# A graph network kernel on one core: index loads on two queues, targets mapped while the order test is out, unit counts moved into the rounds

## The chip, the cores and the metric

The kernel runs on one core of one Trainium2 chip. The metric is the device time of one execution in microseconds, as the median of several runs; less is better.

## What is computed

The reference is four graph layers over 3125 nodes with 128 features and 53125 edges (25000 random pairs in both directions and one loop for each node, sorted by target `dst`). Each layer is a layer norm and an activation, then a convolution whose result is added to `x`:

```python
agg = segment_sum(x[src], dst)                              # layer 0, then two linear maps and a norm over the nodes
alpha = softmax of q[row] . k[col] over the edges of a target   # layer 1: 8 heads, then a feed-forward block
agg = segment_sum(h[src] * dinv[src] * dinv[dst], dst)      # layer 2
agg = segment_sum(relu(x[src] + edge_attr), dst)            # layer 3
```

The indices `src` and `dst` are inputs of the run. The kernel has to read them, to see whether they are sorted, and to make from them the tables by which the work is steered.

## The kernel before

Nodes lie in 25 windows of 125, padded to 128 rows. Edges lie in 416 tiles of 128 (the last overlaps the one before). A *step* of the first table is a pair of an edge tile and a group of 4 target nodes; 1216 such steps are worked off in 152 *rounds* of 8 (`PER`). In round r VectorE makes two one-hot matrices (`onehots_of`, lines 1294 and 1295), TensorE multiplies them 8 times into PSUM (line 2154), ScalarE copies a running sum of the adjacency counts to a stage (line 1828), and SP stores it to memory (line 618). TensorE waits in round r for the copy of round r-1 (`selection_copied`), VectorE for the matmuls of round r-3 (`selected`), ScalarE in round r for the store of round r-3. Beside the rounds each engine does other work at numbers of r that are written out by hand (`beside_round`). From the stored sums VectorE later builds adjacency blocks (lines 555 to 559) and TensorE multiplies them (line 2132). Then come attention with gathers by GpSimd (line 773), the third layer (line 2321) and the fourth with gathers again (line 788). Each engine runs its own instruction list in order; semaphores order the engines among each other. `step(...)` counts an instruction of VectorE up, and `settle()` waits for all so counted.

The change touches the opening, all that is ahead of round 0:

- SP, `load_indices` (lines 491 to 501, called at 565): the tables `dstI` and `srcI`, two large loads, then six small ones behind the wait for GpSimd's clearing. Then `nextI`, which is `dst` shifted by one (568, 569), `x` behind the wait for `x_cleared` (572), and 38 loads of weights, rows and columns (573 to 586). All go out on the one queue.
- GpSimd makes 20 constants (`consts`, lines 738 to 763), reads the flag at 840, and maps `srcI` to padded windows afterwards (`windows_of`, 847).
- VectorE clears part of `x` (940), waits for all `consts` (941), clears three more tiles, waits for all ten index loads (945), and makes the order test: `falls` (948, 949), their sum (951), a matmul on TensorE (1998), and the copy of the result to `unsorted` (955). It reads it into a register (958) and branches (1016 to 1019); with sorted edges the branch does nothing. Then it maps `dstI` (`windows_of`, `padded`), counts for each group of nodes the tiles that end before it (`before4`, 1033, in four blocks of tiles), and makes the f16 tables `hi16`, `src16`, `lo16` (1036 to 1046).
- TensorE sums `before4` over tiles for each share of the groups (2002, 7 shares by 4 blocks) and as a row for the units (2006, 2 halves by 4 blocks).
- VectorE takes the shares (1048), makes `from16` (`groups_reached`, 1065), then `units_ended` (1050 to 1060), which gives `sums_row` and the semaphore `sums_known`. TensorE waits for it ahead of `groups_of_steps(0)` (2013); so does SP ahead of the first store (615). `sums_row` itself is read in `load_sums` (602), in `load_window(0)` first.
- `steps_selected` (1069 to 1077), `table_of_steps` on TensorE (2020 to 2027, three tables) and `piece_tabled` (1079 to 1100) end the first of four pieces: `fine_idx` and `fine_src`, from which the one-hots are made. The pieces 1 to 3 are made beside the rounds, from r = 2, 8 and 13 on (`AFTER_PIECE`), and `piece_tabled` of them comes 9 rounds later.

## Time and profile before

| | us |
|---|---|
| median of 3 runs | 1918.67 (1917.67 to 1919.44) |
| the profiled execution | 1922.28 |
| its span in the profile | 1920.7 |
| busy: TensorE, VectorE, GpSimd, ScalarE | 1457.2, 1378.3, 839.1, 658.5 |
| granted clock of TensorE, mean | 0.86 |

All times in the rows below count from the span's start. The rows of the order in time have: start, duration, engine, line, operation, tiles, how many, and in brackets how long the engine had been idle and who ended that. Consecutive instructions of one group are merged into one row. PE is TensorE, DVE VectorE, ACT ScalarE, POOL GpSimd, and SPq is the sequencer of SP as it issues loads and stores.

### The profile page before, as it was taken

The numbers are of one execution on the slowest core, as the hardware profiler recorded it, in microseconds if no ns is written. First come the engines' busy times: TensorE is split into PE (matmuls) and PEld (weight loads), VectorE is DVE, ScalarE is ACT, GpSimd is POOL, SyncE is SP. The second block draws the span as 40 slices with busy tenths as digits, with TensorE's granted clock in tenths as the row PEclk, the third lists the DMA queues.
The fourth block names the chain that finished last, engine by engine and source line by source line (L and its number), as shares of the span: only waits on it lengthen the run. The fifth ranks groups of instructions, "written<-read, shape, count | busy, mean of one in ns | idle before, by whom it ended". The sixth has DMA issues, their size and how long they took to land. (4 is left out here: it accounts for less than half of the span.)

```text
span 1920.7 us, 38901 instructions
## 1 busy us (share of the span) xinstructions
PE 1457.2 (76%) x10431; PEld 1310.6 (68%) x10432; DVE 1378.3 (72%) x3042; ACT 658.5 (34%) x1444; POOL 839.1 (44%) x889
## 2 busy tenths in 40 slices
PE   4765999997566666666666558699889888988885
PEld 2444888895455655555555436699888888888884
DVE  6896788866676777676767475877777777777763
ACT  0354333325355565555556245200011111111112
POOL 2000000000777777777777201000077777777771
PEclk9855899998678787877787669799999999999997
DMA  3222555541445454445443010144344444444441
GB/s 97 82 85 103 168 168 170 162 149 45 129 126 131 133 131 131 132 130 132 130 128 99 10 59 1 39 138 138 98 125 122 123 113 118 120 117 119 115 114 46
DMA packets 197283, 215.12 MB, mean 112 GB/s; under 512 B 36516, under 2 KB 176790, under 8 KB 197174
## 3 DMA queue, kind: packets, MB, share of 16 engines
q1 hardware_dynamic: 163734, 130.79, 23.2%
q0 software_dynamic: 33440, 82.96, 16.1%
q8 instruction: 58, 0.95, 0.2%
q14 instruction: 51, 0.42, 0.1%
HBM read 175.31 MB, written 38.32 MB: 111 GB/s over the span
## 5 line engine op out<-in xcount | busy, mean ns | idle before, releaser
L788 POOL DMA_INDIRECT gath<-h_rows,idx_stage x385 | 374.2, 972 | 332.3 <-DMA h_rows<-h 215.2
L773 POOL DMA_INDIRECT gath<-qv_rows,idx_stage x220 | 214.2, 974 | 427.8 <-DMA qv_rows<-qkv 361.1
L2332 PE MATMUL ps<-h,scratch 128*128 128x128 f32 x2750 | 321.6, 277 | 4.3 <-DVE scratch L1699 3.9
L2332 PEld LDWEIGHTS ps<-h,scratch 128*128 128x128 f32 x2750 | 316.6, 194 | 5.4 <-DVE scratch L1699 4.8
L1699 DVE TENSOR_TENSOR scratch<-score,ps 128x3200 f32<-128x3200 f32 x55 | 191.7, 3487 | 78.6 <-PE ps L2347 75.4
L773 POOL DMA_INDIRECT scratch<-qv_rows,idx_stage x220 | 212.9, 968 | 67.0 <-issue 64.9
L1828 ACT ACTIVATE qkv<-ps 128x800 uint16 x152 | 127.2, 837 | 229.3 <-PE ps L2154 229.2
L1928 ACT ACTIVATE gath<-gath 128x512 f32<-128x512 f32 x110 | 69.0, 630 | 396.5 <-DVE gath L1723 396.4
L2209 PE MATMUL ps<-qkv,hT 128*128 x880 | 158.9, 340 | 24.9 <-DVE hT L1394 18.0
L2347 PE MATMUL ps<-onehot,gath 128*128 128x128 f32 x880 | 122.7, 288 | 62.3 <-DVE onehot L915 40.8
L2209 PEld LDWEIGHTS ps<-qkv,hT 128*128 128x128 f32 x880 | 149.7, 254 | 29.2 <-issue 28.9
L1249 DVE TENSOR_TENSOR onehot<-iota,score 128x1024 f16<-128x1024 f16 (+1 forms) x254 | 151.5, 637 | 20.5 <-PE ps L2154 18.9
L2132 PE MATMUL ps<-h,qkv 128*128 128x129 f32 x1250 | 161.8, 281 | 0.0
L1439 DVE TENSOR_TENSOR scratch<-ps,scratch 128x144 f32 x440 | 131.7, 299 | 41.8 <-issue 24.8
L2347 PEld LDWEIGHTS ps<-onehot,gath 128*128 128x128 f32 x880 | 107.8, 196 | 70.8 <-issue 70.2
L2132 PEld LDWEIGHTS ps<-h,qkv 128*128 128x128 f32 x1250 | 148.6, 193 | 0.5 <-DVE qkv L559 0.3
L2154 PE MATMUL ps<-onehot 128*128 128x100 f16 x816 | 110.5, 237 | 45.5 <-ACT qkv L1828 23.6
L2321 PE MATMUL ps<-scratch,qkv 128*128 128x128 f32 x1250 | 143.7, 275 | 0.0
L2321 PEld LDWEIGHTS ps<-scratch,qkv 128*128 128x128 f32 x1250 | 141.6, 192 | 0.0
L1877 ACT ACTIVATE onehot<-iota_node,score 128x128 f32<-128x128 f32 x440 | 140.1, 390 | 1.9
L2244 PE MATMUL ps<-scratch,onehot 128*128 128x144 f32 x440 | 95.4, 379 | 51.8 <-DVE scratch L1439 51.5
L2154 PEld LDWEIGHTS ps<-onehot 128*128 128x128 f16 x816 | 79.4, 102 | 79.0 <-issue 58.8
(329 smaller groups left out, 2251.5 us busy)
## 6 DMA issues: line engine op xcount, KB each, us to landing
gath<-sums_rows SPq DMA_DIRECT2D x200, 200.0 KB, 2.9
sums_rows<-qkv SPq DMA_DIRECT2D x152, 200.0 KB, 1.9
gath<-in_edge_attr SPq DMA_DIRECT2D x440, 64.0 KB
score<-dst_rows SPq DMA_DIRECT2D x110, 128.0 KB
gath<-h_rows,idx_stage POOLq DMA_INDIRECT x385
gath<-qv_rows,idx_stage POOLq DMA_INDIRECT x220
scratch<-qv_rows,idx_stage POOLq DMA_INDIRECT x220
score<-edge_src SPq DMA_DIRECT2D x55, 64.0 KB, 3.0
```

The source lines that it names most:

```text
L773: pool.indirect_dma_start(of_group(j)[:, u, :], None, qv_rows[:, :], bass.IndirectOffsetOnAxis(ap=idx_stage[:, j // RING, i:i + 1], axis=0 ...
L788: pool.indirect_dma_start(gath[:, i, 0:width], None, table[:, :], bass.IndirectOffsetOnAxis(ap=idx_stage[:, j // RING, i:i + 1], axis=0)). ...
L1249: return v.tensor_tensor(dst.rearrange("p (u j k) -> p u j k", u=PER, k=2), iota16[:, 0:n].rearrange("p (j k) -> p j k", k=2).unsqueeze(1) ...
L1439: v.tensor_tensor(to, ps[:, c0:c0 + SW], to, ALU.add).then_inc(sem("a_added"), 1)
L1699: v.tensor_tensor(sel_home[home].rearrange("p (b e) -> p b e", b=NW), row.unsqueeze(1).to_broadcast([P, NW, P]), node_of_ps.unsqueeze(2).t ...
L1877: i = a.activation(onehot[:, jj % RING, u * P:(u + 1) * P], iota_node[:, :], ACT.Abs, bias=dloc_in[:, bass.DynSlice(g * U + u, 1)], scale= ...
L2132: i = pe.matmul(ps[:, at:at + D + 1], adj[w % 2][:, b * P:(b + 1) * P], h_one[:, b, :], start=b == 0, stop=b == NW - 1)
L2154: i = pe.matmul(ps[:, bass.DynSlice(at, GW)], lanes16[r % PAIRS][:, u * P:(u + 1) * P], places16[r % PAIRS][:, u * GW:(u + 1) * GW], start ...
L2209: i = pe.matmul(ps[:, j % 2 * BANK + u * D:j % 2 * BANK + (u + 1) * D], onehotT[:, j % 2, u * P:(u + 1) * P], qkv[:, bass.DynSlice(at[u] * ...
L2321: i = pe.matmul(ps[:, w * P:(w + 1) * P], adj[w % 2][:, b * P:(b + 1) * P], w3(bufA)[:, b, :], start=b == 0, stop=b == NW - 1)
L2332: i = pe.matmul(ps[:, B7:B7 + D], sel_home[home][:, b * P:(b + 1) * P], h[:, b, :], start=b == 0, stop=b == NW - 1)
L2347: i = pe.matmul(acc[:, bass.DynSlice(at[u], P)], gath[:, j % RING * U + u, D:2 * D], onehot[:, j % RING, u * P:(u + 1) * P], start=False, ...
```

## The change

- `load_indices` becomes `load_table`, for one table. SP loads `nextI` and then `dstI`; `srcI` is loaded by the queue of ScalarE, with a semaphore of its own, `sources_in`.
- VectorE waits for `consts` later, after the mapping of `dst`; it clears `x` after the three smaller tiles. TensorE waits for the first two of `consts` in place of all.
- VectorE runs `windows_of` for `dstI` between the end of the order test and the copy of its result, and `padded` behind that copy, all ahead of the branch. With unsorted edges both are done again. GpSimd maps `srcI` ahead of its own look at the flag.
- `before4` is added up over its four blocks by three instructions of VectorE, so that TensorE has 7 matmuls in place of 28 and 2 in place of 8.
- The unit counts move: the matmuls (`count_units`) into round 0, `units_ended` into round 1. `groups_of_steps(0)` no longer waits for `sums_known`, `groups_of_steps(1)` does, and SP waits for it in `load_window(0)`.
- The copy of the source column to `fine_src` moves from VectorE to ScalarE (`sources_tabled`), for piece 0 ahead of the rounds and for the pieces 1 to 3 at r = 10, 16 and 21. VectorE waits for it ahead of rounds 0, 38, 76 and 114, TensorE ahead of reusing the bank.
- The semaphore `ends_cleared` is merged into `a_cleared` (not shown in the diff).

```diff
@@ -488,28 +488,26 @@
-def load_indices(eng, dst_in, src_in, done, cleared=None):
+def load_table(eng, src_ap, table, done, cleared=None):
     full = (NCH - 1) * P
-    for src_ap, table in ((dst_in, dstI), (src_in, srcI)):
-        eng.dma_start(table[:, 0:NCH - 1, :], src_ap[0:full * P].rearrange("(c p j) -> p c j", p=P, j=P)).then_inc(done, 16)
+    eng.dma_start(table[:, 0:NCH - 1, :], src_ap[0:full * P].rearrange("(c p j) -> p c j", p=P, j=P)).then_inc(done, 16)
...
         eng.wait_ge(cleared, 2)
-    for src_ap, table in ((dst_in, dstI), (src_in, srcI)):
-        eng.dma_start(table[0:LASTCH, NCH - 1, :], src_ap[full * P:(full + LASTCH) * P].rearrange("(p j) -> p j", j=P)).then_inc(done, 16)
-        eng.dma_start(table[LASTCH:LASTCH + 1, NCH - 1, :], src_ap[LAST_ROW:N_EDGES].rearrange("(p j) -> p j", j=P)).then_inc(done, 16)
-        eng.dma_start(table[0:1, NCH, :], src_ap[LAST_ROW:N_EDGES].rearrange("(p j) -> p j", j=P)).then_inc(done, 16)
+    eng.dma_start(table[0:LASTCH, NCH - 1, :], src_ap[full * P:(full + LASTCH) * P].rearrange("(p j) -> p j", j=P)).then_inc(done, 16)
+    eng.dma_start(table[LASTCH:LASTCH + 1, NCH - 1, :], src_ap[LAST_ROW:N_EDGES].rearrange("(p j) -> p j", j=P)).then_inc(done, 16)
+    eng.dma_start(table[0:1, NCH, :], src_ap[LAST_ROW:N_EDGES].rearrange("(p j) -> p j", j=P)).then_inc(done, 16)
...
-def windows_of(eng, ids, of_window, done):
+def windows_of(eng, ids, of_window, done, base=0):
     eng.tensor_scalar(of_window, ids[:, 0:NCH, :], 1.0 / WN, -(WN // 2) / WN, ALU.mult, ALU.add).then_inc(done, 1)
-    eng.wait_ge(done, 1)
+    eng.wait_ge(done, base + 1)
...
-INDEX_LOADS = 16 * 8
-FIRST_LOADS = INDEX_LOADS + 16 * 2
+TABLE_LOADS = 16 * 4
+FIRST_LOADS = TABLE_LOADS + 16 * 2
@@ -562,11 +560,10 @@
-    load_indices(sp, t['dst'], t['src'], sem("indices_in"), sem("cleared"))
     full = (NCH - 1) * P
...
     sp.dma_start(nextI[0:LASTCH, NCH - 1, :], t['dst'][full * P + 1:(full + LASTCH) * P + 1].rearrange("(p j) -> p j", j=P)).then_inc(sem("indices_in"), 16)
+    load_table(sp, t['dst'], dstI, sem("indices_in"), sem("cleared"))
@@ -607,12 +604,13 @@
+        if w == 0:
+            sp.wait_ge(sem("sums_known"), 1)
...
-    sp.wait_ge(sem("sums_known"), 1)
@@ -833,7 +831,13 @@
         sort_tiles(pool, 0, permute)
-        load_indices(pool, dst_sorted.rearrange("n a -> (n a)"), src_sorted.rearrange("n a -> (n a)"), sem("indices_again"))
+        load_table(pool, dst_sorted.rearrange("n a -> (n a)"), dstI, sem("indices_again"))
+        load_table(pool, src_sorted.rearrange("n a -> (n a)"), srcI, sem("indices_again"))
+        pool.wait_ge(sem("indices_again"), 2 * TABLE_LOADS)
+        windows_of(pool, srcI, src_window, sem("src_windows"), 2)
+    pool.wait_ge(sem("sources_in"), TABLE_LOADS)
+    windows_of(pool, srcI, src_window, sem("src_windows"))
@@ -841,10 +845,7 @@
     with pool.Else():
-        pool.sem_inc(sem("indices_again"), INDEX_LOADS)
-    pool.wait_ge(sem("indices_again"), INDEX_LOADS)
-    windows_of(pool, srcI, src_window, sem("src_windows"))
+        pool.sem_inc(sem("src_windows"), 2)
@@ -937,11 +938,10 @@
-    v.memset(x[96:P, :, :], 0.0).then_inc(sem("x_cleared"), 1)
-    v.wait_ge(sem("consts"), CONSTS)
...
     step(v.memset(falls, 0.0))
+    v.memset(x[96:P, :, :], 0.0).then_inc(sem("x_cleared"), 1)
@@ -951,8 +951,18 @@
     v.sem_inc(sem("fine_by_vector"), 1)
+    tiled = slice(0, NCH)
+    def padded(ids, of_window):
+        step(v.scalar_tensor_tensor(ids[:, tiled, :], of_window, float(P - WN), ids[:, tiled, :], ALU.mult, ALU.add))
+        settle()
+    windows_of(v, dstI, dst_window, sem("dst_windows"))
...
     v.tensor_copy(unsorted[:, :], ps[0:1, 4 * BANK:4 * BANK + 1]).then_inc(sem("flag_ready"), 1)
+    v.wait_ge(sem("dst_windows"), 2)
+    padded(dstI, dst_window)
+    v.wait_ge(sem("consts"), CONSTS)
@@ -1015,26 +1025,28 @@
         sort_edges()
+        v.wait_ge(sem("indices_again"), 2 * TABLE_LOADS)
+        windows_of(v, dstI, dst_window, sem("dst_windows"), 2)
+        v.wait_ge(sem("dst_windows"), 4)
+        v.scalar_tensor_tensor(dstI[:, tiled, :], dst_window, float(P - WN), dstI[:, tiled, :], ALU.mult, ALU.add).then_inc(sem("dst_windows"), 1)
+        v.wait_ge(sem("dst_windows"), 5)
...
         v.sem_inc(sem("so_v"), 1)
-    v.wait_ge(sem("indices_again"), INDEX_LOADS)
-    tiled = slice(0, NCH)
-    def padded(ids, of_window, known):
-        v.wait_ge(known, 2)
-        step(v.scalar_tensor_tensor(ids[:, tiled, :], of_window, float(P - WN), ids[:, tiled, :], ALU.mult, ALU.add))
-        settle()
-    windows_of(v, dstI, dst_window, sem("dst_windows"))
-    padded(dstI, dst_window, sem("dst_windows"))
...
     settle()
+    step(v.tensor_tensor(before4[:, 0, :], before4[:, 0, :], before4[:, 1, :], ALU.add))
+    step(v.tensor_tensor(before4[0:LASTCH, 2, :], before4[0:LASTCH, 2, :], before4[0:LASTCH, 3, :], ALU.add))
+    settle()
+    step(v.tensor_tensor(before4[:, 0, :], before4[:, 0, :], before4[:, 2, :], ALU.add))
+    settle()
...
     step(v.tensor_copy(hi16, int_a))
-    padded(srcI, src_window, sem("src_windows"))
+    v.wait_ge(sem("src_windows"), 4)
+    padded(srcI, src_window)
@@ -1095,12 +1107,10 @@
                                     ps[:, 4 * BANK:4 * BANK + PS].unsqueeze(2).to_broadcast([P, PS, 2]), ALU.mult, ALU.add))
-        step(v.tensor_copy(fine_src[:, c, :], ps[:, 6 * BANK:6 * BANK + PS].unsqueeze(2).to_broadcast([P, PS, 2])))
...
     groups_reached(0)
-    units_ended()
@@ -1258,6 +1268,8 @@
+        if r == 1:
+            units_ended()
@@ -1291,6 +1303,8 @@
             v.wait_ge(sem("selected"), r + 1 - PAIRS)
+        if r * PER % PS == 0:
+            v.wait_ge(sem("sources_tabled"), r * PER // PS + 1)
@@ -1741,6 +1755,8 @@
 def _(a):
+    load_table(a, t['src'], srcI, sem("sources_in"), sem("cleared"))
@@ -1795,7 +1811,16 @@
+    def sources_tabled(p):
+        a.wait_ge(sem("fine_by_tensor"), 4 + 2 * p)
+        a.activation(fine_src[:, p * PS:(p + 1) * PS, :], ps[:, 6 * BANK:6 * BANK + PS].unsqueeze(2).to_broadcast([P, PS, 2]),
+                     ACT.Copy).then_inc(sem("sources_tabled"), 1)
+    sources_tabled(0)
     def beside_round(r):
+        for p, at in enumerate(AFTER_PIECE, 1):
+            if r == at + 8:
+                sources_tabled(p)
@@ -1992,24 +2017,24 @@
-    pe.wait_ge(sem("consts"), CONSTS)
+    pe.wait_ge(sem("consts"), 2)
...
     for q, (b0, _) in enumerate(SHARES):
-        for c, k in enumerate(CHUNKS[:NCH]):
-            i = pe.matmul(ps[0:SHARE, 5 * BANK + q:5 * BANK + q + 1], before4[0:k, c, b0:b0 + SHARE], ones16[0:k, 0:1], start=c == 0, stop=c == NCH - 1)
+        i = pe.matmul(ps[0:SHARE, 5 * BANK + q:5 * BANK + q + 1], before4[:, 0, b0:b0 + SHARE], ones16[:, 0:1], start=True, stop=True)
     i.then_inc(sem("fine_by_tensor"), 1)
-    for q in range(2):
-        for c, k in enumerate(CHUNKS[:NCH]):
-            i = pe.matmul(ps[0:1, (6 + q) * BANK:(6 + q) * BANK + GROUPS // 2], ones16[0:k, 0:1], before4[0:k, c, q * GROUPS // 2:(q + 1) * GROUPS // 2], start=c == 0, stop=c == NCH - 1)
-    i.then_inc(sem("units_counted"), 1)
+    def count_units():
+        for q in range(2):
+            i = pe.matmul(ps[0:1, (6 + q) * BANK:(6 + q) * BANK + GROUPS // 2], ones16[:, 0:1], before4[:, 0, q * GROUPS // 2:(q + 1) * GROUPS // 2], start=True, stop=True)
+        i.then_inc(sem("units_counted"), 1)
...
             pe.wait_ge(sem("fine_by_vector"), 3 + 2 * p)
-            if p == 0:
+            if p == 1:
@@ -2020,6 +2045,8 @@
             pe.wait_ge(sem("fine_by_vector"), 4 + 2 * p)
+        if which == 2 and p:
+            pe.wait_ge(sem("sources_tabled"), p)
@@ -2039,6 +2066,7 @@
         pe.wait_ge(sem("steps_by_vector"), 2)
+        pe.wait_ge(sem("sources_tabled"), PIECES)
@@ -2105,6 +2133,9 @@
     def beside_round(r):
+        if r == 0:
+            pe.wait_ge(sem("sources_tabled"), 1)
+            count_units()
```

## Rows read from the trace of the kernel before

**Rows 1.** Busy by stretch: us, PE, PEld, DVE, ACT, POOL, granted clock, DMA, GB/s.

```profile
198.00:200.00 2.00, 1.78 (x12) 1.62 (x13) 2.00 (x4) 0.44 (x1) 0.00 (x0) 0.50 0.27 102
...
204.00:206.00 2.00, 2.00 (x19) 1.74 (x19) 0.13 (x1) 0.54 (x1) 0.00 (x0) 1.00 0.88 243
```

**Rows 2.** The same view for GpSimd alone, one stretch of the attention.

```profile
700.00:740.00 40.00, 30.25 (x33) 0.85 0.52 135
```

**Rows 3.** VectorE in order of time, 0 to 40 us.

```profile
1.69 2.73 DVE L940 MEMSET x<- 32x3200 f32 x1 [1.56 <-PEq L2370]
8.29 0.12 DVE L942 MEMSET dloc<- 128x72 f32 x1 [3.87 <-POOL lane L763]
...
9.22 0.75 DVE L948 TENSOR_TENSOR scratch<-qkv,gath 128x384 f32<-128x384 int32 x2
...
10.20 0.82 DVE L951 TENSOR_REDUCE qkv<-scratch 128x1 f32<-128x640 f32 x1
...
12.87 0.74 DVE L507 TENSOR_SCALAR scratch<-qkv 128x512 f32<-128x512 int32 x1 [1.36 <-POOLq L844]
...
14.38 0.69 DVE L1025 SCALAR_TENSOR_TENSOR qkv<-scratch,qkv 128x512 int32<-128x512 f32 x1
...
15.79 1.44 DVE L1033 TENSOR_SCALAR hT<-scratch 128x806 f16<-128x806 f16 x4
...
21.42 0.17 DVE L1048 TENSOR_TENSOR scratch<-ps,scratch 115x7 f32<-115x7 f32 x1 [0.45 <-PE ps L2002]
21.62 1.55 DVE L1065 TENSOR_SCALAR hT<-scratch 115x304 f16<-115x304 f16 x7
24.43 0.32 DVE L1054 CAST scratch<-ps 1x50 int32<-1x50 f32 x2 [1.26 <-PE ps L2006]
...
34.90 0.78 DVE L1098 CAST score<-ps 128x608 f16<-128x608 f32 x1
35.83 2.87 DVE L1249 TENSOR_TENSOR onehot<-iota,score 128x1024 f16<-128x1024 f16 x5
38.62 0.56 DVE L1249 TENSOR_TENSOR qkv<-iota,score 128x800 f16<-128x800 f16 x1
```

**Rows 4.** TensorE in order of time, the opening and two rounds.

```profile
17.34 4.04 PE L2002 MATMUL ps<-ones,hT 128*115 128x1 f16 x28 [6.02 <-DVEq L1035]
...
25.64 1.93 PE L2016 MATMUL ps<-hT,ones 115*128 115x304 f16 x7 [1.25 <-DVE sums_row L1060]
29.53 3.77 PE L2025 MATMUL ps<-scratch,hT 128*128 128x304 f16 x12 [1.95 <-DVEq L1077]
37.25 1.13 PE L2154 MATMUL ps<-onehot 128*128 128x100 f16 x8 [3.95 <-DVE onehot L1249]
...
53.02 1.16 PE L2154 MATMUL ps<-onehot 128*128 128x100 f16 x8 [1.26 <-ACT qkv L1828]
...
83.83 1.15 PE L2154 MATMUL ps<-onehot 128*128 128x100 f16 x8 [1.92 <-DVE onehot L1249]
```

**Rows 5.** ScalarE in order of time.

```profile
38.49 1.28 ACT L1828 ACT_TABLE_LOAD   x1 [38.49 <-PE ps L2154]
39.79 0.84 ACT L1828 ACTIVATE qkv<-ps 128x800 uint16 x1
...
47.03 0.84 ACT L1828 ACTIVATE qkv<-ps 128x800 uint16 x1 [1.71 <-PE ps L2154]
...
156.43 0.53 ACT L1807 ACTIVATE score<-ps 128x440 f32<-128x440 f32 x1
```

**Rows 6.** GpSimd and SP in order of time; last the landing of line 618's stores.

```profile
13.41 1.99 POOL L509 TENSOR_SCALAR scratch<-scratch 128x512 f32<-128x512 f32 x1
...
4.42 0.33 SPq L569 DMA_DIRECT2D gath<-in_dst  x1
...
33.78 2.12 SPq L586 DMA_DIRECT2D cols<-in_L_gnn_bf  x4
...
DMA to landing us min/median/max: 1.9/1.9/4.7
```

4 lines of the change are left out of this document (2 added, 2 removed).

## The prediction

> **What bounds the kernel now.** I read the granted clock by stretches first, then the opening engine by engine in order of time, then the rounds. The stretches show which shift survives. From about 198 us TensorE works without a gap and its clock goes from 0.50 to 1.00 [rows 1]; in the two gather stages GpSimd issues one gather after another (33 in 40 us) [rows 2]. Nothing in these stages waits for a time of day: each starts when its predecessor ends. So a microsecond saved ahead of them should be saved at the end, if the 152 rounds (r = 0 at 37.25 [rows 4]) start earlier and keep their pace.
>
> The opening is one chain through VectorE [rows 3]. The vector engine clears x until 4.42, then waits 3.87 for `consts` (20 of them, by GpSimd), until 8.29. Three small memsets follow, the order test from 9.22 to 11.02, TensorE's answer and the copy of the flag until 11.51, 1.36 idle to read it and branch, then from 12.87 the mapping of dst to padded windows and before4 until 17.23. TensorE sums before4 in 28 matmuls until 21.38 [rows 4], which keeps VectorE 0.45. Then come the unit counts, for which `groups_of_steps(0)` is held until 25.64. The one-hots start at 35.83 [rows 3], round 0 at 37.25. The first copy of ScalarE needs a table load: 38.49 to 39.77, copy at 39.79 [rows 5].
>
> After that TensorE, ScalarE and TensorE again set the pace: from the copy of round 0 to that of round 3 (47.03) it is 2.41 a round [rows 5]. The exception that matters is round 18: at 83.83 TensorE had waited 1.92 for VectorE [rows 4], 0.66 more than the 1.26 that it waits in rounds bound by the copy, as the one at 53.02 [rows 4].
>
> **Part 1, start.** The wait for consts moves behind the target mapping, and the x memset (2.73) behind the small ones. The three small ones took 0.9 (8.29 to 9.22) [rows 3], so VectorE, starting at 1.69, ends the x memset at about 5.25. The loads it needs are now six on SP in place of ten, of which the tenth went out at 4.42 [rows 6]; at that pace the sixth goes at about 3.0. The four of src go out on ScalarE's queue. Landing is unseen for these. From below: 1.9 after the issue, the least of the sums stores [rows 6], so 4.9, in time. From above: the last load of before was issued at 4.42 and VectorE was not held at 9.22, so landing took at most 4.8; that gives 7.8, a cost of 2.6. I take 4.9, since 4.8 is only what the row allows, and the least landing was met by 200 KB, as large as the largest here. The test starts at 5.35 in place of 9.22: **minus 3.87**.
>
> **Part 2, test and mapping.** Before: reduce end 11.02 to the end of mapping 15.07, hence 4.05 (0.49 for TensorE and the copy, 1.36 flag and branch, 1.51 for `windows_of`, 0.69 for `padded` [rows 3]). After: `windows_of` 1.51 covers the trip to TensorE, the copy and `padded` follow (0.9), then the flag, which nothing covers now, 1.3 (if the mapping had covered it, it would be 0; at most 1.36). Sum 3.70: **minus 0.35**. The consts wait stands at about 9.5, GpSimd's last constant at 8.3 [rows 3]: covered by 1.2.
> GpSimd now maps src ahead of the flag; its longest step there took 1.99 [rows 6]. It would end about 11, and with its own flag read 12.2. VectorE asks for it only at 15: covered by 3.
>
> **Part 3, before4 summed.** Three additions of 806 f16 columns. None is in the trace. The f16 tensor-tensor of 800 columns took 0.56 [rows 3], and a tensor-scalar of 806 about 0.36 per step (1.44 for four) [rows 3]; so 1.1 to 1.8 with the waits between, and I take the upper, as the operation is the same: **plus 1.75**. In return TensorE does 7 matmuls in place of 28 (4.04 / 28 x 7 = 1.0), beside the source work: its 0.45 goes, **minus 0.45**.
>
> **Part 4, unit counts out.** `groups_reached(0)` ended at 23.17 (21.62 plus 1.55 [rows 3]); TensorE began at 25.64 [rows 4]. Now 0.1 after: **minus 2.37**. The counts come back in round 0 on TensorE (2 matmuls, 0.8, beside ScalarE's copy) and in round 1 on VectorE (1.1, from 24.43 [rows 3] to about 25.5). That is about when VectorE's lead is smallest: its selectors for round 3 are ready at 38.5 and TensorE wants them at 38.5. Cost **0.07**, up to 0.5 if the counts land late.
>
> **Part 5, source copy to ScalarE.** The last copy of VectorE (0.78, start 34.90 [rows 3]) leaves; ready would be 34.99. But ScalarE begins when the tables are there (29.53 plus 3.77 [rows 4]), must load its table (1.28) and copy 608 columns: 0.53 for 440 and 0.84 for 800 [rows 5] give 0.67. It ends 35.3 on the old clock, so the one-hots start at 35.4 and not 35.83: **minus 0.45**. The load then no longer stands at 38.49: **minus 1.30**. Were the load to run ahead of the wait, 0.35 more. In pieces 1 to 3 the same copy lies in ScalarE's idle time between two round copies (1.71 at 47.03 [rows 5]), and VectorE is 0.7 lighter; this pays only at round 18: **minus 0.65**.
>
> **Sum**: -3.87 - 0.35 + 1.75 - 0.45 - 2.37 + 0.07 - 0.45 - 1.30 - 0.65 = **-7.6**. The profiled execution took 1922.28 (span 1920.7 plus 1.6 around it) and would take 1914.6. The median of the three runs is 3.6 lower, 1918.67, and I take the same microseconds off it: **1911.0**.
>
> SP no longer waits for `sums_known` before the first store. It is busy with weights until 35.9 [rows 6], some 0.3 later now as x starts later. The store of round 0, ready at 33.6, so goes out at 36.4 and lands at 38.3 by 1.9; ScalarE's fourth copy (47.03 before [rows 5], 40.0 now) needs it. Covered by 1.7.
>
> **At one place the Trainium skill speaks against the change.** The load took 1.28 and the copy began 0.02 after it [rows 5]. ScalarE: Activation LUTs, What ACT_TABLE_LOAD costs, puts 1283 ns on the load, which agrees, and 1380 ns of drain besides, which this row does not show on an idle engine.
>
> **Rivals.**
> A. The index loads land late (up to 7.8). VectorE's start slips 1.15 to 2.6: total -5 or so, **1913.7**. For it: the loads now go out while three large ones share the engines. Against: less is ahead of the last one than before. Chance 0.10.
> B. SP's backlog: the store of round 0 takes the longest landing seen, 4.7 [rows 6], so 41.1 and not 40.0: **1912.2**. Chance 0.06.
> C. GpSimd is slowed beside VectorE. Its second mapping step took 1.99 while VectorE did both of its own in 1.51 [rows 3, 6]. If the 2.9 us of constants from 5.35 to 8.29 stretch by three, consts come at about 14.5 and VectorE waits 5: gain 2.6, **1916.0**, no change to speak of. Against: the constants of before were made while VectorE cleared x, with no sign of a slowdown. Chance 0.08.
> D. Slower: the clock. In the stage that TensorE fills, 12 matmuls fit 2 us at 0.50 and 19 at 1.00 [rows 1]. If the clock rose 30 us later after the shift it would cost about 30 x (1 - 12/19) = 11, net +3.5 to 4: **1922.6**; it decides from 21 us on. Against: it rose some 4 us after the gaps ended, and that follows the work. Chance 0.04. TensorE: Matmul & The Clock Gate, What's actually happening, says that activity releases the throttle; by that the rise moves with the shift.
> E. The drain after the table load is paid where the copy now stands, and the old place had been free of it by luck: 1.4 later, **1912.4**. The page named above would give this. Chance 0.03.
>
> **How the numbers follow.** Forecast 0.69 at 1911.0, rivals 0.10, 0.06, 0.08, 0.04, 0.03. Its favourable ends: additions 0.5 cheaper, load 0.35 ahead, 0.8 of scatter (the runs lie 1.8 apart), 0.8 for gathers falling in other places: 1908.5. Its unfavourable ends, with B, E and the milder half of A: 1914.5. The range 1908.5 to 1914.5 leaves out C, D and the late half of A, 0.17. A measurement tells about 0.2%, 3.8 us, from no change. Faster: 0.69 + 0.06 + 0.03 + 0.07 of A = 0.85. Same: 0.08 + 0.03 of A = 0.11. Slower 0.04.
>
> **What would show it.** The order test (tensor-tensor on dstI and nextI) starts at 5.3 (A: 6.5 or later, idle put down to a DMA). int_a's shift at 10.8, not held by consts (C). Between before4's last compare and hi16 three additions of 0.5 to 0.6. The first groups matmul starts within 0.2 of VectorE's seventh from16. The table load at 28.0 and the source copy directly behind (E: 1.4 later). Round 0's matmuls at 31.5, its copy at 32.7, round 3's copy at 40.0, round 18's matmuls 7.6 earlier than 83.83, and the clock's rise near 195. If the shift at round 30 is 7.6 but less at the end, my claim that the later stages only follow is the wrong step.

## The result and the profile after

| | before | after |
|---|---|---|
| median beside each other, 20 runs of each | 1920.68 (1916.42 to 1924.70) | 1917.18 (1911.58 to 1921.03) |
| the profiled execution | 1922.28 | 1915.45 |
| its span | 1920.7 | 1913.9 |

The two medians lie 3.5 us apart. The ratio, which is taken over all these runs, is 0.9975, with an interval from 0.9967 to 0.9984: the kernel is faster by 4.8 us (3.1 to 6.3), where 7.6 were forecast. The time itself, 1917.18, lies above the range (1908.5 to 1914.5) and 6.2 above the forecast of 1911.0. Two microseconds of that are the starting point, since the median of before was 1918.67 in the three runs that the prediction started from and 1920.68 over all twenty; the other 4.1 are what the medians gained less than the forecast.

The opening of the changed kernel, VectorE in order of time (start, us, engine, line, operation, tiles, count, and in brackets the idle time before and what ended it):

```profile
2.59 2.73 DVE L944 MEMSET x<- 32x3200 f32 x1 [0.72 <-DVE scratch L943]
8.02 1.17 DVE L948 TENSOR_TENSOR scratch<-qkv,gath 128x384 f32<-128x384 int32 x2 [2.70 <-DMA qkv<-in_dst]
...
9.42 0.82 DVE L951 TENSOR_REDUCE qkv<-scratch 128x1 f32<-128x640 f32 x1
10.40 0.43 DVE L505 TENSOR_SCALAR scratch<-qkv 128x512 f32<-128x512 int32 x1 [0.16 <-DVE qkv L951]
...
11.61 0.69 DVE L957 SCALAR_TENSOR_TENSOR qkv<-scratch,qkv 128x512 int32<-128x512 f32 x1
...
31.44 0.79 DVE L1108 SCALAR_TENSOR_TENSOR score<-scratch,ps 128x608 f16<-128x608 f32 x1
32.37 2.27 DVE L1259 TENSOR_TENSOR onehot<-iota,score 128x1024 f16<-128x1024 f16 x4
35.69 0.31 DVE L1066 CAST scratch<-ps 1x50 int32<-1x50 f32 x2 [1.06 <-PE ps L2031]
```

These answer to [rows 3]. The test starts at 8.02 and not at the forecast 5.35, and what holds it for 2.70 is a load of `dst`. The first one-hots start at 32.37 (35.83 before), and the unit counts come back at 35.69, in round 1.

TensorE, in the same columns ([rows 4] have 28 matmuls of 4.04 us for the shares, and the groups at 25.64):

```profile
17.45 0.86 PE L2026 MATMUL ps<-ones,hT 128*115 128x1 f16 x7 [6.90 <-DVEq L1046]
22.86 1.96 PE L2041 MATMUL ps<-hT,ones 115*128 115x304 f16 x7 [4.55 <-DVEq L1079]
26.77 3.77 PE L2052 MATMUL ps<-scratch,hT 128*128 128x304 f16 x12 [1.95 <-DVEq L1089]
33.79 1.11 PE L2185 MATMUL ps<-onehot 128*128 128x100 f16 x8 [3.25 <-DVE onehot L1259]
34.83 0.83 PE L2031 MATMUL ps<-hT,ones 128*1 128x400 f16 x2
...
113.66 1.16 PE L2185 MATMUL ps<-qkv,onehot 128*128 128x100 f16 x8 [0.77 <-DVE qkv L1259]
```

The groups begin at 22.86, 0.12 behind VectorE's `from16`, and the count matmuls stand in round 0. The last row is round 32, of which more below.

ScalarE. The table load now stands at 2.72, behind its four loads of `src` and not in front of the copy of round 0, where [rows 5] have it:

```profile
2.42 0.27 ACTq L499 DMA_DIRECT2D qkv<-in_src  x1
2.72 1.28 ACT L1816 ACT_TABLE_LOAD   x1 [2.72 <-issue]
30.57 0.68 ACT L1816 ACTIVATE score<-ps 128x608 f16<-128x608 f32 x1 [26.57 <-PE ps L2052]
35.03 0.84 ACT L1853 ACTIVATE qkv<-ps 128x800 uint16 x1 [3.78 <-PE ps L2185]
```

Busy time by stretches (us, PE, PEld, DVE, ACT, POOL, granted clock, DMA share, GB/s), where the throttle ends:

```profile
192.00:194.00 2.00, 2.00 (x12) 1.88 (x12) 2.00 (x3) 0.84 (x1) 0.00 (x0) 0.50 0.27 102
194.00:196.00 2.00, 2.00 (x17) 1.93 (x16) 1.79 (x3) 0.00 (x0) 0.00 (x0) 0.55 0.44 122
196.00:198.00 2.00, 2.00 (x22) 1.81 (x18) 1.18 (x2) 0.84 (x1) 0.00 (x0) 1.00 0.95 265
```

These answer to [rows 1]. There the clock was still at 0.50 from 198 to 200 and TensorE had gaps; here the gaps end at 192 and the clock is at 1.00 from 196 on. The rise came earlier together with the work.

**Where the time went.** I put marks into each trace: the start of the order test, of the first one-hots, of ScalarE's copies of rounds 0, 18 and 60 and of the last one (round 151), and the span. In us:

```
                      test  one-hots  round 0  round 18  round 60  round 151   span   ratio [95%]
before                9.22   35.83    39.79    85.16    189.62    415.09    1920.7
before again          9.23   35.85    39.80    85.18    189.66    415.23    1920.4  0.9999 [0.9990, 1.0007]
after                 8.02   32.37    35.03    79.58    183.15    407.22    1913.9  0.9975 [0.9967, 0.9984]
after again           7.87   32.22    34.90    79.38    182.71    407.21    1909.6  0.9971 [0.9959, 0.9983]
tails split           5.96   30.19    32.88    77.64    181.50    406.58    1912.6  0.9950 [0.9932, 0.9968]
src on SP             6.03   30.27    32.96    77.53    181.14    404.92    1908.1  0.9945 [0.9928, 0.9961]
dst mapped behind     8.11   32.62    35.29    79.90    183.56    408.04    1913.2  0.9962 [0.9947, 0.9976]
units back            7.94   33.51    36.22    80.85    184.59    409.43    1916.6  0.9968 [0.9957, 0.9978]
additions in the idle 7.79   31.04    33.72    78.30    182.12    406.67    1911.2  0.9958 [0.9942, 0.9975]
before + ACT copy     9.22   35.13    37.81    82.44    186.75    410.85    1914.2  0.9983 [0.9974, 0.9992]
flag read beside      8.02   31.77    34.45    79.15    182.78    407.10    1910.2  0.9959 [0.9944, 0.9975]
combination           5.73   28.04    30.70    76.10    179.79    403.63    1907.2  0.9945 [0.9931, 0.9958]
combination again     6.13   28.55    31.20    76.65    180.29    404.04    1910.2  0.9956 [0.9941, 0.9970]
columns later         5.94   28.25    30.93    75.80    180.25    403.96    1910.8  0.9943 [0.9927, 0.9958]
```

At the one-hots the change is 3.46 ahead, at round 0 4.76, at round 18 5.58, and at the last copy 7.87. Two things in this table matter for all that follows. The marks of one kernel agree within 0.6 us between two traces as far as round 151 (before and before again within 0.2). Behind it they don't: from the last copy to the end of the span the two traces of the changed kernel took 1506.7 and 1502.4. So a step of the opening is read from the marks, and a single span or median can't carry a difference of 2 us.

### The profile page after: what moved, and what is told of

It reads as the page before. It is cut to its first block and busy times, and to the rows that moved or that the text cites. A ratio compares the mean times of both kernels' runs of the same rounds, so it can differ in the third digit from the quotient of the medians.

```text
span 1913.9 us, 38855 instructions
## 1 busy us (share of the span) xinstructions
PE 1449.2 (76%) x10404; PEld 1304.6 (68%) x10405; DVE 1376.9 (72%) x3041; ACT 660.7 (35%) x1448; POOL 840.2 (44%) x889
## 5 line engine op out<-in xcount | busy, mean ns | idle before, releaser
L2363 PE MATMUL ps<-h,scratch 128*128 128x128 f32 x2750 | 325.8, 280 | 4.3 <-DVE scratch L1713 3.9
L2363 PEld LDWEIGHTS ps<-h,scratch 128*128 128x128 f32 x2750 | 321.0, 197 | 5.6 <-DVE scratch L1713 4.8
L2275 PE MATMUL ps<-scratch,onehot 128*128 128x144 f32 x440 | 90.7, 366 | 46.5 <-DVE scratch L1453 46.5
```

What stands on the lines that cost most here:

```text
L2363: i = pe.matmul(ps[:, B7:B7 + D], sel_home[home][:, b * P:(b + 1) * P], h[:, b, :], start=b == 0, stop=b == NW - 1)
```

## The experiments

### Which load holds the order test

> The changed kernel, with each load of 31 rows (the tails of nextI, dstI and srcI) cut into one of 16 and one of 15 rows. In the changed kernel the order test waits 2.70 us for the last index load and starts at 8.02, while from 4.5 to 7 us the DMA share is 0.07, one engine in sixteen. Theory 1, the rows of a 31-row load go through one DMA engine one after another: the low stretch goes, the test starts at 5.5 to 6.3, the one-hots at about 30.4 instead of 32.37, the first round's copy near 33.1 instead of 35.03. Theory 2, the loads land late because of their number, the two queues or a fixed time behind the issue: two loads more on the queue, so the test starts at 8.0 to 8.8 and the one-hots at 32.4 or later. The total moves by what the one-hots move, less than a single time can show.

```diff
@@ load_table @@
-eng.dma_start(table[0:LASTCH, NCH - 1, :], src_ap[full * P:(full + LASTCH) * P]...)
+for a_, b_ in ((0, 16), (16, LASTCH)):
+    eng.dma_start(table[a_:b_, NCH - 1, :], src_ap[(full + a_) * P:(full + b_) * P]...)
@@ SP, nextI @@
-sp.dma_start(nextI[0:LASTCH, NCH - 1, :], t['dst'][full * P + 1:(full + LASTCH) * P + 1]...)
+for a_, b_ in ((0, 16), (16, LASTCH)):
+    sp.dma_start(nextI[a_:b_, NCH - 1, :], t['dst'][(full + a_) * P + 1:(full + b_) * P + 1]...)
```

In the changed kernel the test waits although almost nothing is being moved any more. Its transfers by stretches of 1 us:

```profile
3.00:4.00 1.00, 0.98 (x3) 0.07 (x1) 1.00 (x1) 1.00 (x1) 1.00 (x1) 1.00 1.10 308
4.00:5.00 1.00, 0.00 (x0) 0.00 (x0) 1.00 (x1) 0.01 (x1) 1.00 (x2) 1.00 0.41 120
5.00:6.00 1.00, 0.00 (x0) 0.00 (x0) 0.31 (x1) 0.00 (x0) 1.00 (x3) 1.00 0.07 22
```

The columns are as above. A share of 0.07 from 5 to 6 is 1.1 engines of 16, at 22 GB/s. The tail of each table is a load of 31 rows of 512 bytes, and there are three of them, one of `nextI`, one of `dstI` and one of `srcI`. With each cut in 16 and 15 rows the test starts at 5.96. VectorE of that kernel:

```profile
2.59 2.73 DVE L946 MEMSET x<- 32x3200 f32 x1 [0.72 <-DVE scratch L945]
5.96 0.75 DVE L950 TENSOR_TENSOR scratch<-qkv,gath 128x384 f32<-128x384 int32 x2 [0.64 <-DMA qkv<-in_dst]
```

It starts 2.06 earlier for more loads, not fewer, and the one-hots are 2.18 earlier. Theory 2 of the expectation is out: the test waited behind the unsplit tails. A wait of 0.64 for a load is left all the same, so that the forecast 5.35 is not reached even here. The Trainium skill, DMA: Bandwidth & Descriptors, Why a DMA increments its semaphore by 16 and not by 1, says that a load issued by SP or ScalarE is spread over the largest number of engines up to 16 that divides the outermost dimension of both its sides, and that 127 partitions put everything on one. For 31 rows that is one engine, for 16 and 15 rows sixteen and fifteen; the 1.1 busy engines and the 2.06 us agree.

> The changed kernel, with the four loads of srcI back on SP, behind those of dstI: the two queues undone alone. Theory 1 (31-row loads queue up in one DMA engine): the rows of srcI no longer stand ahead of the last rows of dstI, 33 packets of about 23 ns, so the order test starts about 0.8 earlier, at 7.2, and the one-hots at 31.6. Theory 2 (the second queue helps, as loads are issued side by side): no load of dstI comes sooner, the test stays at 8.0 or comes later. ScalarE's table load: if it stands early because no wait precedes it in its instruction list, it stays at the start of the program.

```diff
@@ SP @@
 load_table(sp, t['dst'], dstI, sem("indices_in"), sem("cleared"))
+load_table(sp, t['src'], srcI, sem("sources_in"))
@@ ScalarE @@
-load_table(a, t['src'], srcI, sem("sources_in"), sem("cleared"))
```

```profile
6.03 0.75 DVE L949 TENSOR_TENSOR scratch<-qkv,gath 128x384 f32<-128x384 int32 x2 [0.72 <-DMA qkv<-in_dst]
```

That is VectorE again, its test. Put behind those of `dst` on the same queue, the loads of `src` cost the test nothing: it starts at 6.03, as early as with split tails, although the tails of `nextI` and `dstI` have their 31 rows. So it was with the second queue of the change that the loads that are needed first landed 2.0 us later. The transfers of the changed kernel from 5 to 6 us show both queues at work on one engine's worth of it (queue, packets, MB, share of 16 engines):

```profile
DMA packets 44, 0.02 MB, mean 22 GB/s; under 512 B 2, under 2 KB 44, under 8 KB 44
q10 hardware_dynamic: 29, 0.01, 4.8%
q1 hardware_dynamic: 15, 0.01, 2.4%
```

q1 is SP's queue and q10 is ScalarE's, which is gone when SP issues all. Together they have 7.2% of 16 engines, which is 1.15, and two packets in three are `src`, which is needed last. Either remedy alone, splitting the tails or taking `src` out of their way, brings the 2 us; so it takes both, tails on a single engine and the `src` loads beside them, to make the loss. The expectation had 0.8 for the rows of the `src` tail; the large load of `src` also goes out ahead of the tail of `dst`, but how the other 1.2 come about no run singles out. The mapping on GpSimd, for which the `src` loads are meant, starts at 8.54 there against 8.30, as it has its constants to make first. Both kernels keep their 2 us as far as round 18 (77.5 and 77.6 against 79.6), and both ratios lie below that of the change.

### What mapping during the test brings

> The changed kernel, but the targets' window (two tensor_scalars) and their padding follow the branch again instead of running while the order test is out; nothing else differs. If the move is worth what the traces give it, 0.7 us: in the changed kernel the flag arrives during the mapping (cast at 11.49) and the branch is passed only after it, so what is hidden is the stretch between the partial sums and the flag, 9.42+0.82 to 11.49, of which the two tensor_scalars cover 1.2; the first one-hots then come at 33.0 to 33.8 (32.37 and 32.22 in the changed kernel). Against that: VectorE and GpSimd map at the same time in the changed kernel, and its tensor_scalars next to GpSimd took 0.70 against 0.43; if the overlap costs as much as it hides, the first one-hots stay at 32.2 to 32.5.

```diff
 v.sem_inc(sem("fine_by_vector"), 1)
-windows_of(v, dstI, dst_window, sem("dst_windows"))
 v.wait_ge(sem("fine_by_tensor"), 1)
 v.tensor_copy(unsorted[:, :], ps[0:1, 4 * BANK:4 * BANK + 1]).then_inc(sem("flag_ready"), 1)
-v.wait_ge(sem("dst_windows"), 2)
-padded(dstI, dst_window)
...
 with v.Else():
     v.sem_inc(sem("so_v"), 1)
+windows_of(v, dstI, dst_window, sem("dst_windows"))
+v.wait_ge(sem("dst_windows"), 2)
+padded(dstI, dst_window)
```

VectorE of that kernel:

```profile
8.11 1.17 DVE L948 TENSOR_TENSOR scratch<-qkv,gath 128x384 f32<-128x384 int32 x2 [2.80 <-DMA qkv<-in_dst]
...
10.67 0.15 DVE L961 CAST unsorted<-ps 1x1 int32<-1x1 f32 x1 [0.34 <-PE ps L2019]
12.26 0.43 DVE L505 TENSOR_SCALAR scratch<-qkv 128x512 f32<-128x512 int32 x1 [1.44 <-issue]
12.72 0.43 DVE L507 TENSOR_SCALAR scratch<-scratch 128x512 f32<-128x512 f32 x1
13.18 0.69 DVE L957 SCALAR_TENSOR_TENSOR qkv<-scratch,qkv 128x512 int32<-128x512 f32 x1
```

From the test to the one-hots it takes 24.51, the changed kernel 24.35 in both traces. So the reordering is worth 0.16 us, and the 0.7 of the expectation did not come. The 1.35 to 1.44 us in which VectorE reads the flag and branches stay in either order, and what the mapping covers, TensorE's answer, it partly gives back beside GpSimd (L507 takes 0.71 there and 0.43 here).

> The changed kernel, without the wait for padded's result ahead of the read of the flag (it stands behind the branch instead). In the changed kernel VectorE stands idle 1.35 us from the end of padded to its next instruction. My theory: the read and the branch belong to the queue and can run while padded (0.69) is under way, so 0.6 of the 1.35 is hidden: the one-hots start 0.6 earlier relative to the order test than the 24.35 of the changed kernel. Rival: the read of a register waits for the engine to be empty in any case, 24.3.

```diff
 step(v.scalar_tensor_tensor(ids[:, tiled, :], of_window, float(P - WN), ids[:, tiled, :], ALU.mult, ALU.add))
-settle()
...
 with v.If_ne(flag, 0):
+    settle()
     sort_edges()
...
     v.sem_inc(sem("so_v"), 1)
+settle()
```

The padding of `srcI` keeps its `settle()`, now behind the call. VectorE:

```profile
11.61 0.69 DVE L957 SCALAR_TENSOR_TENSOR qkv<-scratch,qkv 128x512 int32<-128x512 f32 x1
13.05 0.43 DVE L1036 TENSOR_SCALAR scratch<-qkv 128x512 int32<-128x512 int32 x1 [0.76 <-DVE qkv L957]
```

The flag read now runs beside the padding, and of its 1.35 us 0.59 are gone: the shift starts at 13.05 and not at 13.65, the one-hots at 31.77 and not at 32.37. The rest stays.

### The unit counts and the additions

> The changed kernel, with the unit counts back in the opening (2 matmuls on summed blocks, units_ended ahead of steps_selected, groups_of_steps(0) behind sums_known). My theory: VectorE and TensorE pay it in full, TensorE's groups start 1.2 to 1.6 later than 22.86 (the matmuls lie beside VectorE, its six instructions of 1.1 us do not), the one-hots at about 33.8 instead of 32.37, the first copy 1.4 later, and round 18's copy later by as much. Rival, the rounds take it back because in the changed kernel VectorE had its smallest lead in rounds 1 to 3: at round 3 the difference is under 0.5.

```diff
@@ VectorE @@
 groups_reached(0)
+units_ended()
 steps_selected(0)
...
-if r == 1:
-    units_ended()
@@ TensorE @@
+for q in range(2):
+    i = pe.matmul(ps[0:1, (6 + q) * BANK:(6 + q) * BANK + GROUPS // 2], ones16[:, 0:1], before4[:, 0, q * GROUPS // 2:(q + 1) * GROUPS // 2], start=True, stop=True)
+i.then_inc(sem("units_counted"), 1)
...
-if r == 0:
-    pe.wait_ge(sem("sources_tabled"), 1)
-    count_units()
...
-if p == 1:
+if p == 0:
     pe.wait_ge(sem("sums_known"), 1)
```

VectorE of that kernel:

```profile
21.11 1.55 DVE L1077 TENSOR_SCALAR hT<-scratch 115x304 f16<-115x304 f16 x7
22.80 0.32 DVE L1066 CAST scratch<-ps 1x50 int32<-1x50 f32 x2
...
33.51 2.87 DVE L1260 TENSOR_TENSOR onehot<-iota,score 128x1024 f16<-128x1024 f16 x5
```

With the counts back in the opening the one-hots are 1.14 later than in the change, 1.22 from the start of the test, and 1.27 at round 18. No wait for TensorE stands ahead of the cast at 22.80, where rows 3 have 1.26 of one at 24.43. So the 2.35 that the opening lost here are two things: 1.2 for VectorE's five instructions, by moving them, and, as the remainder, about 1.15 for the wait on eight matmuls, which the sum over the four blocks had removed already. Moving them into rounds 0 and 1 costs nothing that the marks show.

> The changed kernel, with the three additions of before4 moved behind groups_reached(0), into the 2.1 us in which VectorE waits for TensorE, and the shares summed by 28 matmuls again. My theory: -1.75 for the additions, +0.45 for TensorE's 4.0 us beside VectorE's 3.6, so the one-hots start at about 31.1 instead of 32.37 and round 18's copy is 1.3 earlier than 79.58. Rival, TensorE's 28 matmuls hold VectorE longer than before or the additions slow the groups: no gain, 32.3.

```diff
@@ VectorE @@
-step(v.tensor_tensor(before4[:, 0, :], before4[:, 0, :], before4[:, 1, :], ALU.add))
...
 groups_reached(0)
+step(v.tensor_tensor(before4[:, 0, :], before4[:, 0, :], before4[:, 1, :], ALU.add))
...
 steps_selected(0)
@@ TensorE, shares of the groups @@
-i = pe.matmul(ps[0:SHARE, ...], before4[:, 0, b0:b0 + SHARE], ones16[:, 0:1], start=True, stop=True)
+for c, k in enumerate(CHUNKS[:NCH]):
+    i = pe.matmul(ps[0:SHARE, ...], before4[0:k, c, b0:b0 + SHARE], ones16[0:k, 0:1], start=c == 0, stop=c == NCH - 1)
```

The additions cost 1.83 where the change has them, ahead of the tables. Behind `groups_reached(0)` VectorE waits 2.11 for TensorE anyway, and there they fit:

```profile
19.58 0.17 DVE L1055 TENSOR_TENSOR scratch<-ps,scratch 115x7 f32<-115x7 f32 x1 [0.44 <-PE ps L2027]
19.78 1.55 DVE L1072 TENSOR_SCALAR hT<-scratch 115x304 f16<-115x304 f16 x7
21.48 0.58 DVE L1109 TENSOR_TENSOR hT<-hT 128x806 f16<-128x806 f16 x1
21.98 0.56 DVE L1110 TENSOR_TENSOR hT<-hT 31x806 f16<-31x806 f16 x1
22.57 0.58 DVE L1112 TENSOR_TENSOR hT<-hT 128x806 f16<-128x806 f16 x1
23.52 0.47 DVE L1078 TENSOR_TENSOR scratch<-scratch,ps 128x304 f16<-128x304 f16 x1 [0.37 <-PE ps L2042]
```

The 28 matmuls and their 0.44 of wait are back, and still the one-hots come 1.10 earlier, counted from the test (24.35 to 23.25), and 1.33 by the clock.

### The source copy alone

> The kernel before, with one part of the change alone: the source copy of each piece goes to ScalarE (sources_tabled) in place of VectorE. My theory: the copy of 0.68 ends before VectorE's own three instructions, so the one-hots start 0.78 earlier (35.05 for 35.83); ScalarE's table load is not held by the wait any more but runs at the start of the program, so the copy of round 0 starts 2.06 earlier (37.7 for 39.79) and round 18's 2.7 earlier (82.5 for 85.16). Rival, my recorded working: the load stands behind the wait for TensorE's tables at 33.3, so the one-hots start only 0.45 earlier and round 0's copy 1.75 earlier.

```diff
@@ the kernel before, VectorE, piece_tabled @@
-step(v.tensor_copy(fine_src[:, c, :], ps[:, 6 * BANK:6 * BANK + PS].unsqueeze(2).to_broadcast([P, PS, 2])))
@@ ScalarE @@
+def sources_tabled(p):
+    a.wait_ge(sem("fine_by_tensor"), 4 + 2 * p)
+    a.activation(fine_src[:, p * PS:(p + 1) * PS, :], ps[:, 6 * BANK:6 * BANK + PS].unsqueeze(2).to_broadcast([P, PS, 2]), ACT.Copy).then_inc(sem("sources_tabled"), 1)
+sources_tabled(0)
...
+for p, at in enumerate(AFTER_PIECE, 1):
+    if r == at + 8:
+        sources_tabled(p)
...
```

ScalarE of that kernel:

```profile
0.95 1.28 ACT L1801 ACT_TABLE_LOAD   x1 [0.95 <-PEq L2383]
33.33 0.68 ACT L1801 ACTIVATE score<-ps 128x608 f16<-128x608 f32 x1 [31.10 <-PE ps L2037]
37.81 0.84 ACT L1838 ACTIVATE qkv<-ps 128x800 uint16 x1 [3.80 <-PE ps L2167]
```

The table load stands at 0.95, ahead of the wait that the copy has, so its 1.28 are off the path altogether; in the kernel before it came behind TensorE's answer [rows 5]. Why it is placed ahead of the wait in the one and behind it in the other, no run shows. The one-hots gain 0.70, round 0 1.98, round 18 2.72, and the last copy 4.24. This one part is more than half of the change's 7.87 at the last copy.

### Better versions, and SP's backlog

> The changed kernel with three edits that the runs so far point to: srcI loaded by SP behind dstI (one queue, test at 6.03), the additions of before4 in VectorE's idle time (one-hots 1.2 earlier relative to the test), the flag read beside padded. My theory: they add up, the one-hots at 30.3 - 1.2 - 0.6 = 28.5, round 0's copy at 31.2, and the store of round 0 not before SP has issued the last weights at 35.8; ScalarE's copy of round 3 would come at 38.3, so the stores may begin to hold ScalarE by some tenths. The time is 5 to 6 us under that of the changed kernel less 1 for this, about 0.9940 of the kernel before. Rival: SP's weights hold the rounds fully, as the first store can't go before 35.8, and all behind is as late as in the run with src on SP.

The edit is the `src` loads on SP, the additions in the wait and the flag read beside the padding together. ScalarE of it:

```profile
35.39 0.84 ACT L1855 ACTIVATE qkv<-ps 128x800 uint16 x1 [1.52 <-PE ps L2188]
38.72 0.84 ACT L1855 ACTIVATE qkv<-ps 128x800 uint16 x1 [2.50 <-DMA sums_rows<-qkv]
```

Its one-hots start at 28.04, 4.33 earlier than in the change. But SP is still busy with parameters until 35.65, the first store goes out at 35.69, and ScalarE's copy of round 3 has to wait for it: here is the backlog of rival B, reached once the rounds start 4 us earlier than in the change.

> The same kernel as the combination with the source loads on SyncE, the additions in VectorE's wait and the flag read without the settle ahead of it, for a second trace and a second interval beside the next kernel: 0.9945 again within 0.0015, first one-hots at 28.0, first store at 35.7, and ScalarE's copy of round 3 held by a store again (2.5 us of idle), if SyncE's backlog of parameter loads is what holds it.

The ratio is 0.9956, the one-hots start at 28.55, and the copy of round 3 stands at 39.38 (38.72 in the first trace), held again.

> The combination, with SyncE's last 15 or so parameter loads (the columns, 0.43 to 0.47 us of issue each, the last of them ending at 35.65) issued two at a time behind the stores of the first rounds instead of ahead of the first store. If SyncE's backlog is what holds the stores there, the first store comes at 31.6 instead of 35.7, ScalarE's copy of round 3 is no longer held (at 37.8 instead of 38.7), and the later copies come 0.9 earlier too: the time falls by a further 0.9 us. If the stores have slack again within a few rounds, the copies of round 18 are at 76.1 in both and the time is the same.

```diff
-for name in COLS:
-    sp.dma_start(col[name], t[name].rearrange("(f a) -> f a", a=1)).then_inc(sem("weights_in"), 16)
-for c in range(HC):
-    sp.dma_start(bf1[c], ...).then_inc(sem("weights_in"), 16)
+columns = [(col[name], t[name]) for name in COLS] + [(bf1[c], t['L1_gnn_bf1'][c * P:(c + 1) * P]) for c in range(HC)]
...
 sp.dma_start(sums_rows[r * P:(r + 1) * P, :], stage_u16[r % STAGES_U]).then_inc(sem(f"sums_stored{r % STAGES_U}"), 16)
+for to, of in columns[2 * r:2 * r + 2]:
+    sp.dma_start(to, of.rearrange("(f a) -> f a", a=1)).then_inc(sem("weights_in"), 16)
```

ScalarE, rounds 2 and 3:

```profile
35.66 0.84 ACT L1854 ACTIVATE qkv<-ps 128x800 uint16 x1 [1.52 <-PE ps L2187]
38.20 0.84 ACT L1854 ACTIVATE qkv<-ps 128x800 uint16 x1 [1.71 <-PE ps L2187]
```

The sequencer of SP:

```profile
31.80 0.35 SPq L614 DMA_DIRECT2D sums_rows<-qkv  x1
32.19 0.93 SPq L616 DMA_DIRECT2D cols<-in_L_gnn_b  x2
34.16 0.34 SPq L614 DMA_DIRECT2D sums_rows<-qkv  x1
```

The hold is gone: the first store goes out at 31.80, and round 3 follows round 0 by 7.27, against 8.02 and 8.18 in the two traces of the combination. At round 18 the distance from the one-hots is 47.55, against 48.06 and 48.10, so the backlog costs 0.8 at round 3 and 0.5 at round 18. At round 60 it is 152.00, against 151.75 and 151.74: this version lacks a gain that the others have at round 32 (below), so that nothing of the 0.5 is left. The three ratios (0.9945, 0.9956, 0.9943) can't be told apart. Their centres, 10.6, 8.5 and 10.9 us of 1920.7, lie beyond that of the change, and the gain of the combination is shown twice. By time alone none of the three can be told from the version with the `src` loads on SP (0.9945); by the marks the first trace of the combination is 2.2 ahead of that one at the one-hots and 1.3 at the last copy.

### Both kernels again

> The changed kernel once more, word for word, for a second trace and a second set of times in one group with the others. My theory: the opening repeats within 0.2 us (one-hots at 32.4, last round's copy 7.5 to 8 us earlier than before's 415.09), while the two gather stages differ by 1 to 3 us from execution to execution and make the scatter of the times; the ratio to the kernel before lies between 0.9960 and 0.9970. Rival: a part of the 7 us is given back behind the rounds each time, so that the ratio stays at 0.9975 or above and the gather stages are longer than before's in each trace.

> The kernel before, word for word, for the scatter of its late stages: its last copy of the order stage was at 415.1 and its end at 1920.7, 1505.6 later, against 1502.4 to 1506.7 in the two traces of the changed kernel (last copies 407.22 and 407.21, spans 1913.9 and 1909.6). If the stages behind the order stage scatter by themselves, this trace has its copies at the same times up to round 60 (39.8, 85.2, 189.6, within 0.5) and its end anywhere from 1915 to 1922, and the ratio's interval holds 1. If the late stages depend on the opening, the difference between last copy and end is 1505.6 within 0.5 again.

The opening repeats to 0.2 us in both, and the ratio of the kernel before to itself is 0.9999 (0.9990 to 1.0007). The last copy stands at 407.22 and 407.21, and at 415.09 and 415.23. From there to the end it is 1505.6 and 1505.2 for the kernel before, 1506.7 and 1502.4 for the changed one, and between 1503.1 and 1507.2 for the ten others; the mean of these twelve traces is 1504.9. So the stages behind the order stage keep what was gained ahead of them on the average. The two traces of the changed kernel differ by 4.3 there and those of the combination (1503.6 and 1506.1) by 2.5; those of the kernel before differ by only 0.4, so this repetition could not decide between its two theories.

Inside the rounds a gain of the opening is not carried unchanged either. Against the changed kernel, the split tails are 2.18 ahead at the one-hots, 1.94 at round 18 and 0.64 at the last copy; the flag read 0.60, 0.43 and 0.12; the additions 1.33, 1.28 and 0.55; only the `src` loads on SP keep theirs, with 2.10, 2.05 and 2.30. The last copies of one kernel's two traces differ by 0.01 to 0.41, so more than scatter is in this. It comes behind round 18, and its cause is open.

Against the gain at the last copy the timed gains (one minus the ratio, of 1920.7) are: change 4.8 for 7.9, again 5.6 for 7.9, tails split 9.6 for 8.5, `src` on SP 10.6 for 10.2, mapping behind 7.3 for 7.0, units back 6.1 for 5.7, additions 8.1 for 8.4, copy alone 3.3 for 4.2, flag 7.9 for 8.0, combination 10.6 and 8.5 for 11.5 and 11.1, columns later 10.9 for 11.1. Nine of the twelve agree within 1.1 us. The changed kernel itself stays 2 to 3 short in both its comparisons; the second interval (3.3 to 7.9) still reaches its 7.9, the first does not. I have no cause for that.

## Why the prediction was right and where it was wrong

The forecast said faster, which it is. Its size was 7.6, and 4.8 (3.1 to 6.3) was measured. The step that failed is the landing of the index loads in part 1, the largest term of the sum: -3.87 was forecast and -1.20 measured. Step by step, forecast and the two profiled traces:

| step | forecast | measured |
|---|---|---|
| start of the test (part 1) | -3.87 | -1.20 |
| test to mapped targets (part 2) | -0.35 | -0.22 |
| additions (part 3) | +1.75 | +1.83 |
| TensorE's wait for the shares (part 3) | -0.45 | -0.83; 0.45 is that wait, the rest is shorter gaps and rows around it |
| unit counts out (part 4) | -2.37 | -2.35 |
| source copy (part 5) | -0.45 | -0.70 |
| table load out of round 0 (part 5) | -1.30 | -1.30 |
| counts back in rounds 0 and 1 (part 4), by round 3 | +0.07 | -0.15 |
| round 18 (part 5) | -0.65 | -0.67 |
| rounds 18 to 60 | 0 | -0.89 |
| rounds 60 to 151 | 0 | -1.40 |

These add up to -7.9 at the last copy; the marks say -7.87. The forecast of -7.6 is met there by luck and not for its own reasons: 2.7 were missing at the start, and 2.3 came behind round 18. The prediction named as a sign of its error a shift of 7.6 at round 30 that shrinks to the end. What the marks show is the other way round, 5.75 at round 30 and 7.87 at the last copy. Behind that the twelve traces keep the gain on the average, yet the timed gain of the changed kernel, 4.8, is 3.1 short of its last copy, which is open as said above.

**Part 1 failed, and it was the largest term.** "I take 4.9" for the landing of the index loads rested on the shortest landing of the trace, that of a 200 KB store with nothing beside it. It measured about 7.9, since the test waited until 8.02, and rival A's upper bound of 7.8 was the better reading: it came from the very loads in question. The size of a load was the wrong measure. What held the test were loads of 16 KB in 31 rows, which together kept one engine busy while the `src` loads of the second queue went through it beside them. Without these beside it, or with the tails split, the test starts at about 6.0, which is still 0.6 behind the forecast. Rival A had a chance of 0.10, and happened in full. Its argument for (large loads share the engines) named the wrong sharers; its argument against (less is ahead of the last load than before) overlooked that `src` was no longer behind `dst` but beside it.

**Part 2** was right in sign, and too large by itself. The experiment with the mapping behind the branch gives 0.16. In the pair of traces the shorter way is partly eaten by the test itself, which takes 1.17 instead of 0.75 now that it runs beside GpSimd's mapping; the forecast had put the two beside each other and given that no price.

**Parts 3 and 4** were right to 0.1 in the additions and the counts. What the forecast didn't see is that they were not independent: half of the 2.35 belongs to the sum over blocks. Nor did it ask whether the additions had to stand on the path; a wait of 2.11 for TensorE was waiting for them.

**Part 5**: "must load its table (1.28)", once the tables are there, was wrong, since the load ran at 2.72. The forecast had named this case, at 0.35 more; 0.25 came. That leaves VectorE's own column as the last ahead of the one-hots (L1108 ends at 32.23). Round 0 and round 18 were right to 0.02.

**Behind round 18** the forecast had nothing, and 2.3 us came. Of these 0.85 stand at round 32, where TensorE waited 1.63 for VectorE in the kernel before and 0.77 in the changed one (the row at 113.66). The row of the kernel before:

```profile
120.22 1.15 PE L2154 MATMUL ps<-qkv,onehot 128*128 128x100 f16 x8 [1.63 <-DVE qkv L1249]
```

The copy of round 32 gains in every trace of the change and of its variants, by 0.6 to 0.9, but for two kernels: the copy alone on the kernel before (121.55 to 118.83, the 2.72 that it had at round 18) and the version with the columns later. So it isn't the source copy alone. It is a wait for VectorE, so it should hang on how VectorE's work beside the rounds falls against them; that I only argue, no run singles it out. Another 1.4 come bit by bit behind round 60, where TensorE never stops. The kernel with the copy alone has 1.4 of this as well, all others have 0.4 to 1.8, and the two traces of before differ by 0.1. Why such rounds run 0.01 to 0.02 us shorter stays open. No term of the sum had either gain.

**Rivals.** B did not happen: the first store went out at 35.89, behind a copy that ended at 35.87, and no copy of ScalarE waited for one. It takes a start that is 4 us earlier still, as the combination shows, and then costs 0.5 at round 18. C did not happen: GpSimd ended its constants at 8.21, as before. But VectorE sat idle in the changed kernel from 5.32 on, while they were made, so the better test is the kernel with `src` on SP, whose order test runs beside them from 6.03: they end at 8.46, 0.25 later. D did not: the granted clock was at 1.00 from 196 on, earlier by about as much as the work. E did not: there was no gap behind the table load, since it lay nowhere near a copy; the Trainium skill, ScalarE: Activation LUTs, What ACT_TABLE_LOAD costs, has a drain of 1380 ns beside the load at every switch to another set, and the changed kernel can't show one, as ScalarE was idle for 26 us behind the load.

**The range** took 0.8 for scatter, from three runs 1.8 apart, and only on its favourable side. Twenty runs of the kernel before span 8.3 us, and its median moved by 2.0 with the occasion (and to 1923.96 with the last experiments). A forecast in microseconds from three runs needed some 3 us for that alone. As a ratio the forecast was 0.9960, and 0.9975 (to 0.9967) was measured.

## What to carry to other kernels

A load is last by its shape and its neighbours, not by its size: look at the row count of small tails, cut one that falls on a single engine into parts that spread, and issue what is needed last behind what is needed first rather than beside it on another queue. Before work is moved off the critical path or added to it, look for a wait in which it fits at no cost; here the additions and the flag read did. In both kernels that have it, a first copy on ScalarE far ahead of the rounds took the table load out of them. And check at the end of the stage, not only at its start, what is left of a gain: of 2.18 us at the one-hots 0.64 stood at the last copy.
